# State-space stage with its follow-up steps one turn later, in an eight-core layer kernel

## The diff under test

Every step that follows the gelu of a tile is done one turn later: on ScalarE the second norm's statistics stand last in the turn, the normalisation is of tile i - 2, the transposes' copy of i - 3, and the exponential of i - 5 stands ahead of the gelu; on VectorE the first norm is of tile i - 1; on TensorE the transposes are of i - 3 and the sims of i - 4. The sum for the mean is scaled by 1/D in ScalarE's instruction, so that GpSimd's chain has four steps in place of five, in both places. After the last turn the steps are interleaved anew, and the first two tiles' gates stand between the last key selections. The stores are ordered to match.

```diff
@@ -208,13 +208,17 @@
                 load_xy(sp, 0)
                 load_xy(sp, 1)
                 load_xy(sp, 2)
+        store_xy(sp, NT - 5)
+        store_x1t(sp, NT - 3)
 
         sp.wait_ge(s_y, NT)
         load_x1T(sp, 1)
-        for i in range(NT - 5, NT):
-            if i >= NT - 3:
-                store_x1t(sp, i)
-            store_xy(sp, i)
+        store_xy(sp, NT - 4)
+        store_x1t(sp, NT - 2)
+        store_xy(sp, NT - 3)
+        store_x1t(sp, NT - 1)
+        store_xy(sp, NT - 2)
+        store_xy(sp, NT - 1)
         for n in range(NCY):
             if n + 1 < NCY:
                 if n > 0:
@@ -338,37 +342,34 @@
         g.tensor_tensor(s[:, 5:6], s[:, 4:5], mhalf[:], ALU.pow).then_inc(s_first, 1)
 
 
+
     def pool_second(g, i):
-        b = 5 * i
+        b = 4 * i
         s = st[i % 2]
         g.wait_ge(s_ls, 2 * (i + 1))
-        g.tensor_scalar(s[:, 12:13], s[:, 10:11], 1.0 / D, None, ALU.mult).then_inc(s_second, 1)
+        g.tensor_scalar(s[:, 13:14], s[:, 10:11], s[:, 10:11], s[:, 11:12], ALU.mult, ALU.subtract).then_inc(s_second, 1)
         g.wait_ge(s_second, b + 1)
-        g.tensor_scalar(s[:, 13:14], s[:, 12:13], s[:, 12:13], s[:, 11:12], ALU.mult, ALU.subtract).then_inc(s_second, 1)
+        g.tensor_scalar(s[:, 13:14], s[:, 13:14], -1.0, EPS, ALU.mult, ALU.add).then_inc(s_second, 1)
         g.wait_ge(s_second, b + 2)
-        g.tensor_scalar(s[:, 13:14], s[:, 13:14], -1.0, EPS, ALU.mult, ALU.add).then_inc(s_second, 1)
+        g.tensor_tensor(s[:, 6:7], s[:, 13:14], mhalf[:], ALU.pow).then_inc(s_second, 1)
         g.wait_ge(s_second, b + 3)
-        g.tensor_tensor(s[:, 6:7], s[:, 13:14], mhalf[:], ALU.pow).then_inc(s_second, 1)
-        g.wait_ge(s_second, b + 4)
-        g.tensor_scalar(s[:, 7:8], s[:, 12:13], s[:, 6:7], -1.0, ALU.mult, ALU.mult).then_inc(s_second, 1)
+        g.tensor_scalar(s[:, 7:8], s[:, 10:11], s[:, 6:7], -1.0, ALU.mult, ALU.mult).then_inc(s_second, 1)
 
 
...
@@ -525,28 +526,28 @@
             if blocks:
                 pe_own_bu(t, i // 4 + 1, blocks[0])
             pe_y_half(t, i, 1)
+            if i >= 3:
+                pe_tr(t, i - 3)
             if blocks:
                 pe_own_bu(t, i // 4 + 1, blocks[1])
             if i == 0:
                 pe_fold(t)
-            if i >= 2:
-                pe_tr(t, i - 2)
-            if i >= 3:
-                pe_sims(t, i - 3)
+            if i >= 4:
+                pe_sims(t, i - 4)
 
         pe_g(t, 0, 0)
+        pe_tr(t, NT - 3)
+        pe_sims(t, NT - 4)
+        pe_g(t, 0, 1)
         pe_tr(t, NT - 2)
         pe_sims(t, NT - 3)
-        pe_g(t, 0, 1)
-        pe_sims(t, NT - 2)
         pe_g(t, 0, 2)
         pe_g(t, 0, 3)
+        pe_tr(t, NT - 1)
+        pe_sims(t, NT - 2)
         pe_up(t, 0, 0)
-        pe_tr(t, NT - 1)
-        pe_up(t, 0, 1)
         pe_sims(t, NT - 1)
-        pe_up(t, 0, 2)
-        for i in range(3, 8):
+        for i in range(1, 8):
             pe_up(t, 0, i)
         pe_g(t, 1, 0)
         pe_g(t, 1, 1)
@@ -618,7 +619,7 @@
                       accum_out=st[i % 2][:, 2:3]).then_inc(s_sq, 1)
 
     def act_norm(sc, i):
-        sc.wait_ge(s_second, 5 * (i + 1))
+        sc.wait_ge(s_second, 4 * (i + 1))
 
         if i >= 2:
             sc.wait_ge(s_tr, i - 1)
@@ -630,7 +631,7 @@
         sc.wait_ge(s_ln, 4 * (i + 1))
 
         sc.wait_ge(s_sq, min(i + 2, NT))
-        sc.activation(junk, acc[i], AF.Identity, accum_out=st[i % 2][:, 10:11]).then_inc(s_ls, 1)
+        sc.activation(junk, acc[i], AF.Identity, scale=1.0 / D, accum_out=st[i % 2][:, 10:11]).then_inc(s_ls, 1)
         sc.wait_ge(s_ls, 2 * i + 1)
         sc.activation(junk, acc[i], AF.Square, scale=1.0 / 32.0, accum_out=st[i % 2][:, 11:12]).then_inc(s_ls, 1)
 
...
@@ -703,35 +704,39 @@
         sc.wait_ge(s_softplus, 2)
         sc.activation(spa[:], spa[:], AF.Ln).then_inc(s_softplus, 1)
         for i in range(NT):
+            if i >= 5:
+                act_exp(sc, i - 5)
             act_gelu(sc, i)
             if i == 0:
                 for kc in range(KC):
                     sc.wait_ge(s_fold, kc + 1)
                     sc.activation(wk[:, kc * 512:(kc + 1) * 512], (ps[6] if kc % 2 == 0 else ps[5])[:],
                                   AF.Copy).then_inc(s_wk, 1)
+            if i >= 3:
+                act_trev(sc, i - 3)
+            if i >= 2:
+                act_norm(sc, i - 2)
             if i >= 1:
                 act_stat(sc, i - 1)
-            if i >= 4:
-                act_exp(sc, i - 4)
-            if i >= 1:
-                act_norm(sc, i - 1)
-            if i >= 2:
-                act_trev(sc, i - 2)
+        act_exp(sc, NT - 5)
+        act_norm(sc, NT - 2)
         act_gev(sc, 0, 0)
+        act_trev(sc, NT - 3)
         act_stat(sc, NT - 1)
+        act_exp(sc, NT - 4)
+        act_gev(sc, 0, 1)
         act_trev(sc, NT - 2)
-        act_gev(sc, 0, 1)
-        act_exp(sc, NT - 4)
         act_norm(sc, NT - 1)
+        act_exp(sc, NT - 3)
         act_gev(sc, 0, 2)
-        act_exp(sc, NT - 3)
         act_gev(sc, 0, 3)
         act_trev(sc, NT - 1)
 
         sc.wait_ge(s_sims, NT)
         act_h(sc, 0, 0)
+        act_exp(sc, NT - 2)
         act_h(sc, 0, 1)
-        act_exp(sc, NT - 2)
+        act_silu(sc, 0)
         for i in range(2, 6):
             act_h(sc, 0, i)
         act_exp(sc, NT - 1)
@@ -739,7 +744,6 @@
         act_h(sc, 0, 7)
         act_gev(sc, 1, 0)
         act_gev(sc, 1, 1)
-        act_silu(sc, 0)
         act_sT(sc, 0)
         act_silu(sc, 1)
         act_gev(sc, 1, 2)
@@ -1018,22 +1022,34 @@
         for n in range(KC):
             dve_own_scan(v, 0, n)
         for i in range(NT):
+            if i >= 1:
+                dve_norm(v, i - 1)
             for n in next_blocks(i):
                 dve_own_scan(v, i // 4 + 1, n)
-            dve_norm(v, i)
+            if i >= 5:
+                dve_c2(v, i - 5)
             if i >= 4:
-                dve_c2(v, i - 4)
-            if i >= 3:
-                dve_c1(v, i - 3)
+                dve_c1(v, i - 4)
+
+        dve_norm(v, NT - 1)
+        dve_c2(v, NT - 5)
+        dve_c1(v, NT - 4)
+        dve_select(v, 0, 0)
+        dve_first(v, 0, 0)
         dve_c2(v, NT - 4)
         dve_c1(v, NT - 3)
+        dve_second(v, 0, 0)
+        dve_arg(v, 0, 0)
         dve_c2(v, NT - 3)
         dve_c1(v, NT - 2)
+        dve_select(v, 0, 1)
+        dve_first(v, 0, 1)
         dve_c2(v, NT - 2)
         dve_c1(v, NT - 1)
-        dve_gates(v, 0, 0, None, ())
+        dve_sum(v, 0)
+        dve_second(v, 0, 1)
+        dve_arg(v, 0, 1)
         dve_c2(v, NT - 1)
-        dve_gates(v, 0, 1, None, ())
         dve_gates(v, 0, 2, 0, (0, 1))
         dve_gates(v, 0, 3, 0, (2, 3))
         dve_gates(v, 1, 0, 0, (4, 5))
```

More of the change, by code:

```diff
@@ L362, in pool_small2 @@
         g.wait_ge(s_ls2, 2 * (i + 1))
-        g.tensor_scalar(s[:, 12:13], s[:, 10:11], 1.0 / D, None, ALU.mult).then_inc(s_small2, 1)
+        g.tensor_scalar(s[:, 13:14], s[:, 10:11], s[:, 10:11], s[:, 11:12], ALU.mult, ALU.subtract).then_inc(s_small2, 1)
         g.wait_ge(s_small2, b + 1)
-        g.tensor_scalar(s[:, 13:14], s[:, 12:13], s[:, 12:13], s[:, 11:12], ALU.mult, ALU.subtract).then_inc(s_small2, 1)
+        g.tensor_scalar(s[:, 13:14], s[:, 13:14], -1.0, EPS, ALU.mult, ALU.add).then_inc(s_small2, 1)
         g.wait_ge(s_small2, b + 2)
-        g.tensor_scalar(s[:, 13:14], s[:, 13:14], -1.0, EPS, ALU.mult, ALU.add).then_inc(s_small2, 1)
+        g.tensor_tensor(s[:, 6:7], s[:, 13:14], mhalf[:], ALU.pow).then_inc(s_small2, 1)
         g.wait_ge(s_small2, b + 3)
-        g.tensor_tensor(s[:, 6:7], s[:, 13:14], mhalf[:], ALU.pow).then_inc(s_small2, 1)
-        g.wait_ge(s_small2, b + 4)
-        g.tensor_scalar(s[:, 7:8], s[:, 12:13], s[:, 6:7], -1.0, ALU.mult, ALU.mult).then_inc(s_small2, 1)
+        g.tensor_scalar(s[:, 7:8], s[:, 10:11], s[:, 6:7], -1.0, ALU.mult, ALU.mult).then_inc(s_small2, 1)
     def pe_bu(t, g, n, bank):
@@ L687, in act_stat2 @@
             sc.wait_ge(s_ls2, 2 * i)
-        sc.activation(junk2, acc[i], AF.Identity, accum_out=s[:, 10:11]).then_inc(s_ls2, 1)
+        sc.activation(junk2, acc[i], AF.Identity, scale=1.0 / D, accum_out=s[:, 10:11]).then_inc(s_ls2, 1)
         sc.wait_ge(s_ls2, 2 * i + 1)
@@ L694, in act_fin @@
         if i < 12:
-            sc.wait_ge(s_small2, 5 * (i + 1))
+            sc.wait_ge(s_small2, 4 * (i + 1))
         else:
```

## The computation

```python
# L0_attn_u: 4 x 4096 x 1024 f32
a = -softplus(A_diag)
bu = einsum('bld,nd->lbn', u, Bmat)
x_t = a * x_(t-1) + bu_t                                   # scan over 4096 steps
y = einsum('lbn,on->blo', xs, Cmat) + einsum('bld,od->blo', u, Dmat)
act = gelu(y)
normed = nan_to_num((act - mean) * rsqrt(var + eps) * gamma + beta)
x = layernorm(u + normed)                                  # "x1" below

q = x @ W_q.T;  sim = q . keys                             # 4 heads, 2 x 64 keys
top 8 of each half, then top 8 of their 64 sums -> scores, indices
w = silu(einsum(x, down_embed[indices]) * softmax(scores))
experts = einsum(w, up_embed[indices])
dense = silu(x @ W_up.T) @ W_down.T                        # 4096 wide
x = layernorm(x + dense + experts)
```

## Where the time went without the edit

| | before |
|---|---|
| median of 3 runs | 1378.81 us (1378.11 to 1393.45) |
| profiled execution | 1373.84 us |
| span of the slowest core | 1372.3 us |
| busy PE / DVE / ACT / POOL | 1219.1 / 1014.1 / 673.1 / 205.7 us |
| PE busy, 200 to 250 us | 44.89 of 50 us |
| PE busy, 250 to 300 us | 35.55 of 50 us |
| PE busy, 300 to 350 us | 30.71 of 50 us |
| PE busy, 350 to 400 us | 34.61 of 50 us |
| PE busy, 600 to 700 us | 92.51 of 100 us |

### Its profile

One profiled execution on the slowest core, in us unless ns is written; L12 is line 12 of the kernel. 1 busy time (PEld: TensorE's weight loads), 2 busy tenths in 40 slices (PEclk: granted clock), 3 DMA queues, 4 the chain that ended last, 5 costly groups with the idle time before them and its releaser, 6 DMA issues.

```text
span 1372.3 us, 17600 instructions; the slowest of 8 cores (1364.7 to 1372.3 us)
## 1 busy us (share of the span) xinstructions
PE 1219.1 (89%) x5952; PEld 561.7 (41%) x5952; DVE 1014.1 (74%) x1223; ACT 673.1 (49%) x728; POOL 205.7 (15%) x278
## 2 busy tenths in 40 slices
PE   5989898866668898979999999999999999898975
PEld 2434344432224343434444444444444444343432
DVE  3744677665369889798897978879797797777743
ACT  0005578777464445353535535454453545656552
POOL 2002533443100000000000000000000001526331
PEclk9999999988889999999999999999999999999998
DMA  9992423144631010525601144630113571211012
GB/s 147 170 181 57 96 77 108 62 97 142 104 88 45 26 47 24 107 42 130 136 16 47 37 95 88 119 93 24 47 54 77 108 134 59 67 41 63 23 47 92
DMA packets 34887, 110.36 MB, mean 80 GB/s; under 512 B 3824, under 2 KB 3952, under 8 KB 29296
## 3 DMA queue, kind: packets, MB, share of 16 engines
q0 software_dynamic: 9360, 57.84, 22.8%
q1 hardware_dynamic: 25440, 51.40, 12.0%
HBM read 141.90 MB, written 16.78 MB: 116 GB/s over the span
## 4 chain that ended last, share of the span: by engine, by line
PE 68%; ACT 9%; issue 8%; DVE 7%; POOL 4%; DMA 3%; another core or an unknown queue 0%; ACTq 0%; DVEq 0%; POOLq 0%; SPq 0%
PE ps L461 14%; PE ps L474 14%; PE ps L493 13%; PE ps L497 13%; PE ps L380 6%; PE ps L399 2%; PE ptr L508 2%; PE ps L406 2%; DMA x1t_h<-arena 1%; PE ps L445 1%; DVE arena L962 1%; POOL st L351 1%; ACT arena L626 1%; DVE arena L957 1%; DMA xy_h<-arena 1%
## 5 line engine op out<-in xcount | busy, mean ns | idle before, releaser
L666 ACT ACTIVATE arena<-arena 128x4096 bf16<-128x4096 bf16 x64 | 231.2, 3613 | 200.2 <-DVE arena L957 200.2
L474 PE MATMUL ps<-arena 128*128 128x512 bf16 x1024 | 237.3, 389 | 29.1 <-ACT arena L670 29.1
L493 PE MATMUL ps<-arena 128*128 128x512 bf16 x1024 | 244.6, 383 | 3.1 <-ACT arena L670 3.1
L497 PE MATMUL ps<-arena 128*128 128x512 bf16 x1024 | 242.0, 379 | 0.0
L461 PE MATMUL ps<-arena 128*128 128x512 bf16 x1024 | 231.3, 384 | 3.7 <-ACT arena L662 3.7
L984 DVE TENSOR_TENSOR arena<-arena,ps 128x512 f32<-128x512 f32 x128 | 87.6, 685 | 118.1 <-PE ps L497 117.8
L474 PEld LDWEIGHTS ps<-arena 128*128 128x128 bf16 x1024 | 100.1, 100 | 152.6 <-issue 44.2
L932 DVE TENSOR_TENSOR arena<-arena 128x1024 bf16<-128x1024 uint16 x256 | 159.4, 685 | 0.0
L461 PEld LDWEIGHTS ps<-arena 128*128 128x128 bf16 x1024 | 100.5, 99 | 125.9 <-issue 12.2
L497 PEld LDWEIGHTS ps<-arena 128*128 128x128 bf16 x1024 | 100.2, 98 | 121.2 <-issue 0.5
L493 PEld LDWEIGHTS ps<-arena 128*128 128x128 bf16 x1024 | 100.0, 98 | 120.9 <-issue 6.2
(11 more groups left out here) (97 smaller groups left out, 1025.4 us busy)
## 6 DMA issues: line engine op xcount, KB each, us to landing
arena<-x1t_h SPq DMA_DIRECT2D x16, 1024.0 KB, 5.7
arena<-xy_h SPq DMA_DIRECT2D x64, 256.0 KB, 2.7
arena<-det POOLq DMA_DIRECT2D x8, 1024.0 KB, 14.4
arena<-u_tok SPq DMA_DIRECT2D x16, 512.0 KB, 3.6
arena<-wupt POOLq DMA_DIRECT2D x8, 1024.0 KB, 15.3
arena<-wdnt POOLq DMA_DIRECT2D x8, 1024.0 KB, 10.8
arena<-uem POOLq DMA_DIRECT2D x8, 1024.0 KB, 15.5
out<-arena POOLq DMA_DIRECT2D x16, 512.0 KB, 3.0
```

Source lines behind the costliest of these rows:

```text
L474: m = t.matmul(ps[2 + i % 2][:], half(wu, i // 4)[:, kc * 512 + (i % 4) * 128: kc * 512 + (i % 4 + 1) * 128], rhs[:, kc], start=(kc == 0), ...
L493: t.matmul(bank[:], hs[:, ic * CH + tt * 128: ic * CH + (tt + 1) * 128], half(wd, h)[:, ic * 512:(ic + 1) * 512], start=(ic == 0), stop=False)
L497: m = t.matmul(bank[:], sT[(4 * n + tt) % 6][:, ec * 128:(ec + 1) * 128], half(we, h)[:, ec * 512:(ec + 1) * 512], start=False, stop=(ec = ...
L666: sc.activation(mw[q % 2], mw[q % 2], AF.Silu, scale=1.0 / XS).then_inc(s_silu, 1)
```

## Measured

The edit saved 3.9% of the run time.

The changed kernel takes 1324.38 us (median of 4 runs, 1324.16 to 1325.52), against 1378.93 us (1378.11 to 1393.45) before in the same comparison: 54.5 us less, ratio 0.9608 with a 95% interval of 0.9589 to 0.9627. A run on another chip gave 1322.05 us against 1376.51 us, ratio 0.9623 (0.9567 to 0.9679). The forecast was 1344 us, range 1325 to 1364: the right side, and 20 us too timid.

What follows compares the result with a forecast made beforehand. The prediction took the state-space stage to be bound by a chain going round every turn, with ScalarE waiting for GpSimd's statistics. Its terms, 23 - 5 + 10 + 7 = 35 us, gave 1344 us, range 1325 to 1364.

Steps and rivals of the forecast that it cites:

- the turns' term: State-space turns: about 2.1 us less in each of eleven turns, 23 us, with 5 us given back for the xy store.
- The new turn: State-space stage: 13.2 us a turn against 15.37, with ScalarE needing 12.6 us and TensorE 12.6 to 13.
- The xy store: Behind the weight loads: less slack between a tile's selection and the next exp, 5 us given back.
- The hand-over: After the last turn: x1t store queued ahead of the weight loads, partly offset by drain and xy store, net 10 us gained.
- The gates: First gates done between the last selections: spare TensorE some of its 12.0 us wait for summed gates, 7 us gained.
- The way to slower: Exp waits for the xy store every turn, turn near 15 us, deeper drain: 1392 us; slower by over 2% 0.04.
- the deeper drain: After the last turn: one turn more to drain, which in the slower case adds a turn of 13 us.
- the two terms behind them: Terms after the turns: the tail, net 10 us gained, and the first gates between the last selections, 7 us gained.

## Review

### Why the prediction was right in kind and 20 us short

**The main cause.** The turn of the state-space stage was held by a loop: ScalarE summed a tile, GpSimd turned the sums into a scale, and ScalarE stood still until it could normalise the same tile. That wait was 2.75 us in each turn of 15.37 us. With the normalisation a turn later there is no wait, and the turn is 12.54 us. Three kernels show that the wait is paid in full: 3.90 us of wait and a turn of 16.53 us with the normalisation alone put back in the turn of its sums, 2.75 and 15.37 us before the change, 1.8 and 14.46 us with only one of GpSimd's five steps taken out of the kernel before. Each time 12.6 to 12.7 us are left. With the normalisation put back the kernel took 1387.36 us against 1373.97 us of the kernel before on that chip (and no more than it on the cores with the same granted clock): the whole gain is gone. The shorter chain alone gave 11 to 13 us. The turns as a whole, first to last gelu, went from 230.8 to 193.1 us: 37.7 of the 54.5 us. That the later normalisation is needed is shown; no run moved it alone in the kernel before, so whether it would be enough by itself is open.

The forecast had this mechanism and its sign right. It went wrong in the size of the turns' term: 18 us in all, where 37.7 were measured, in three parts.

**The first four turns were left out: 9 us.** They had mostly shorter turns before (16.4, then 12.8 to 14.2 us), so the forecast counted eleven turns, from the fifth gelu on. Yet in three of the four ScalarE waited 5.5 to 5.9 us for GpSimd, since no exp fills the gap yet: 57.3 us before, 48.4 after, 8.9 us that no term held.

**The new turn was priced too long: 7 us.** The forecast worked out 12.6 us for ScalarE and 12.6 to 13 us for TensorE, and then took 13.2 us a turn, a surcharge for which it gave no reason. But with every dependence a turn old the engines ran at their work: turns of 12.5 us while TensorE was the longer, its seven groups and the transposes back to back, and 12.3 us in most of the last ones, where ScalarE was, with one of 13.8 us at the start and one of 12.8 us between. The ten undisturbed turns from the fifth gelu on took 153.9 us before and 125.9 us after, 27.9 us less, where 2.1 us each make 21. TensorE also ran slower before: in every second turn a group of sims took 3.12 us in place of 1.73, after an idle TensorE, and the granted clock was 0.94 and 0.97 in the windows 170 to 200 and 200 to 250 us, against 1.00 after. That did not set the turn, which was 15.37 us with the slow group and without it.

**The xy store was overpriced: 4 us.** The forecast gave back 5 us for the turn that meets the weight loads, as the store of the key factors has less slack in the new order. It does block, but it blocked before too. Before and after:

```profile
314.24 0.64 ACT L652 ACTIVATE arena<-arena 128x512 uint16<-128x512 f32 x1 [7.25 <-DMA xy_h<-arena]
```

```profile
287.16 0.64 ACT L653 ACTIVATE arena<-arena 128x512 uint16<-128x512 f32 x1 [6.64 <-DMA xy_h<-arena]
```

The disturbed turn was 19.60 us and is 18.79 us, 0.8 less, where the forecast made it 2.9 longer.

**The hand-over gave its 10 us, for another reason.** Last gelu to last sims: 46.8 to 37.2 us, 9.7 less, and 10 were forecast. That the number fits is luck, since its reason did not hold. The forecast read the row of 19.57 us, the time of the store of x1 tile 13, as a wait of the last transposes' copy. In the trace of the kernel before, ScalarE stood still for that store for 5.06 us and, just before it, for 8.48 us for an xy store:

```profile
373.70 0.65 ACT L652 ACTIVATE arena<-arena 128x512 uint16<-128x512 f32 x1 [8.48 <-DMA xy_h<-arena]
...
380.37 1.02 ACT L643 ACTIVATE arena<-ptr 128x1024 bf16<-128x1024 bf16 x1 [5.06 <-DMA x1t_h<-arena]
```

TensorE stood for that copy for 11.4 us. The reason named, that the store is now queued ahead of the weight loads, was wrong too: with the store put back behind the xy store of tile 12 the kernel took 1322.28 us, ratio 0.9596, no slower than the change. The store used to be late because its queue waited for tile 12's factors, 6 us past the first load; the factors are early now, in either order. Which of the moved steps on ScalarE and VectorE makes them early was not separated.

**The gates were rightly priced.** 7 us were forecast for doing the first two tiles' gates between the last selections. With these gates, and the first silu, behind the selections, as before, the kernel took 1331.12 us against 1322.05 us on one chip, 9.1 us, and TensorE's wait for the summed gates went from 12.2 to 20.8 us. In the ledger of the two slowest cores only 1.9 us of the gain stand between the last sims and the first out product, where ScalarE's first silu and the exps now lie between TensorE's up products (4.66 us of wait there), and 4.3 us come after it.

**The way to slower did not happen.** The fear was that the exp, now ahead of the gelu, waits for the xy store every turn and keeps the turn near 15 us. ScalarE waited for xy stores 9.1 us in three waits up to 450 us, one of them the 6.64 us above. Nor did the deeper drain add a turn of 13 us: the stretch behind the last gelu became shorter.

The sum by measured terms: turns 37.7, hand-over to the last sims 9.7, sims to the first out product 1.9, later 4.3, in all 53.6 us, where 35 were forecast; the shortfall of about 19 us is all in the turns (37.7 against 18), and the two terms behind them came to 15.9 us against 17.

### What to carry to other kernels

A round trip between engines inside a loop body (sum here, scale there, use here) cost its uncovered wait in every turn of this loop; with the use moved one turn on, the turn fell to the busiest engine's work. When the remaining dependences all have a turn of slack, price the new turn at that work itself, without a surcharge, and count the first turns too. A shorter helper chain is worth its microseconds only while the chain is on the loop: 11 to 13 us before the order changed, nothing that could be resolved after it. And a row of the chain that ended last gives how long a transfer took, not how long an engine waited for it: 19.57 us and 5.06 us here. Look up the engine's own idle time.

### What the runs showed that was not expected

- GpSimd's one-column steps are slower beside VectorE. With VectorE idle the last four steps of its chain took 0.37, 0.19, 0.57 and 0.26 us, 1.87 us from start to end (kernel before, 352.66 to 354.53 us). Beside VectorE's norm of the next tile the same four took 1.01, 1.03, 1.02 and 0.93 us, 4.48 us from start to end, in the kernel with the normalisation put back, and each ended 0.06 to 0.42 us behind the end of a VectorE instruction (POOL 214.51 + 1.01 = 215.52 and DVE 213.99 + 1.29 = 215.28, and so on). The Trainium skill, SBUF — State Buffer, section "SBUF: two separate sides", says that the two engines share a port pair, which an instruction of GpSimd holds to its end while the other engine blocks, and so does one of VectorE in a two-port mode or, against a GpSimd instruction that reads SBUF, with two inputs in SBUF. The rows agree with that; no run changed VectorE's work alone, so the cause is not shown.
- Two table loads a turn cost 1.28 us each and no more: in the changed kernel the load stands from 203.60 us, right behind an instruction that ends at 203.58, and the exp follows at 204.89. The Trainium skill, ScalarE: Activation LUTs, section "What ACT_TABLE_LOAD costs", gives 1283 ns and a drain of about 1380 ns beside it for every switch to a different set; the first agrees, the drain is not seen here, and the measurement decides.
